# Gated cross-attention and grouped FFN on one core: masked products behind the first product, a four-slot weight group, and an edited head

## The diff under test

In the head: 41 warm-up transposes in place of 62; the second tile of x is issued on ScalarE's queue; the reciprocal square root has 10 steps in place of 12 (the shift is folded into a multiplication by -0.5, the second refinement is shorter); the statistics and the square root of the next batch are separate, and the latter stands behind the low parts of the keys; the first projection takes all high weights before the low ones; the output weights are split later. In the FFN, for quads 3 to 21 of the first pass (`long_group_b`): masked products between product 1 and product 6, group B has four slots (S1, G1, S3, U1) and waits for product 4, group C has one (S4), and GpSimd makes the weight sums ahead of the low parts of group B.

```diff
--- before.py
+++ after.py
@@ -28,7 +28,7 @@
 UNITS = PASSES * PAIRS
 QUADS = 2 * UNITS
 UNIT_TILES = TOKENS // P
-WARM_UP = 62
+WARM_UP = 41
 WARM_BETWEEN = 8
 SLICE = P // HALF_G
 STACK = 4 * HALF_E
@@ -37,6 +37,7 @@
 W_G0, W_S2, W_U0, W_S1, W_G1, W_S3, W_U1, W_S4 = range(8)
 GROUP_A, GROUP_B, GROUP_C = slice(0, 3), slice(3, 6), slice(6, 8)
 GROUP_A_LATER = slice(0, 2)
+GROUP_B_LONG, GROUP_C_SHORT = slice(3, 7), slice(7, 8)
 
 T1, T4, T3, T2, X00, X10, X11 = range(7)
 GATE, UP, DIFF = range(3)
@@ -45,9 +46,8 @@
 EPS = 1e-5
 NEG_INF = -1e9
 RSQRT_SEED = float(0x5F3759DF)
-REFINE = 2
 CUBIC = 0.375 ** 0.5
-NORM_STEPS = 4 + 4 * REFINE
+NORM_STEPS = 10
 ROUTE_STEPS = (1, 5, 6)
 
 ORDER = (X00, T2, X10, T1, T3, T4, X11)
@@ -66,6 +66,11 @@
 def early_tiles(q):
 
     return 0 if q <= 2 or q == QUADS - 1 else 2
+
+
+def long_group_b(q):
+
+    return 3 <= q < QUADS // 2
 
 
 def late_sum(q):
@@ -163,7 +168,7 @@
         var_eps = always("var_eps", [P, NT], F32)
         newton = always("newton", [P, NT], F32)
         rstd = always("rstd", [P, NT], F32)
-        seed = always("seed", [P, NT], I32)
+        seed = always("seed", [P, NT], F32)
         scrap = always("scrap", [P, 1], F32)
         stats_2 = always("stats_2", [P, ST, 6], F32)
         mv_2 = always("mv_2", [P, ST, 2], F32)
@@ -422,8 +427,7 @@
 
         @block.sync
         def _(sp):
-            for t in range(ST):
-                sp.dma_start(xres[:, t, :], x_tiles[:, t, :]).then_inc(s_x0[t], 16)
+            sp.dma_start(xres[:, 0, :], x_tiles[:, 0, :]).then_inc(s_x0[0], 16)
 
             def weight(m):
 
@@ -758,6 +762,12 @@
             def group_a(quad):
                 return GROUP_A if quad.first_pass else GROUP_A_LATER
 
+            def group_b(quad):
+                return GROUP_B_LONG if long_group_b(quad.q) else GROUP_B
+
+            def group_c(quad):
+                return GROUP_C_SHORT if long_group_b(quad.q) else GROUP_C
+
             def wd_low(u, j):
                 pool.wait_ge(s_wd_hi, 2 * u + j + 1)
                 hi, lo = wd_of(u)
@@ -787,10 +797,12 @@
                     weight_low(after, 0, group_a(after))
                     if q == 2:
                         act_low(quads[1], 1)
-                    weight_low(after, 1, GROUP_B)
-                    if 3 <= q < QUADS - 2:
+                    if 3 <= q < QUADS - 2 and long_group_b(q + 1):
                         weight_sums(quads[q + 2])
-                    weight_low(after, 2, GROUP_C)
+                    weight_low(after, 1, group_b(after))
+                    if 3 <= q < QUADS - 2 and not long_group_b(q + 1):
+                        weight_sums(quads[q + 2])
+                    weight_low(after, 2, group_c(after))
                     if q == 1:
                         act_low(quads[0], 1)
                     if q < 3:
@@ -804,6 +816,7 @@
 
         @block.scalar
         def _(eng):
+            eng.dma_start(xres[:, 1, :], x_tiles[:, 1, :]).then_inc(s_x0[1], 16)
             nc.scalar.preload_act_table(ACT.Exp)
             eng.dma_start(gains_raw[:], gains).then_inc(s_gains, 16)
             eng.dma_start(inv_raw[:], inv_map).then_inc(s_small, 16)
@@ -899,8 +912,6 @@
                 if part.first:
                     context_keys_hi(b)
                     context_values_hi(b)
-                    for j in range(2):
-                        weight_hi(3, j)
 
                 def key_hi(j):
                     hi_of(s_k, s_k_hi, 2 * b + j + 1, kt_hi[:, 2 * j:2 * j + 2, S:KEYS], bank[2 + j][:])
@@ -912,7 +923,10 @@
                 if part.route:
                     x2_whole(r, 4)
                 key_hi(1)
-                if not part.first:
+                if part.first:
+                    for j in range(2):
+                        weight_hi(3, j)
+                else:
                     context_keys_hi(b)
                 if part.stack:
                     soft_exp(b - 3)
@@ -1085,8 +1099,12 @@
                 if q == 2:
                     act_high(quads[1], 1)
                 if after and q >= 1:
-                    eng.wait_ge(s_m7, q + 1)
-                    weight_high(after, 1, GROUP_B)
+                    if long_group_b(q + 1):
+                        eng.wait_ge(s_m4, q + 1)
+                        weight_high(after, 1, GROUP_B_LONG)
+                    else:
+                        eng.wait_ge(s_m7, q + 1)
+                        weight_high(after, 1, GROUP_B)
                 if q == 0:
                     first_sum(after)
                 if q == 1:
@@ -1099,7 +1117,7 @@
                     down_weights(UNITS - 1)
                 if after:
                     eng.wait_ge(s_m3, q + 1)
-                    weight_high(after, 2, GROUP_C)
+                    weight_high(after, 2, GROUP_C_SHORT if long_group_b(q + 1) else GROUP_C)
                 if quad.j == 1:
                     act_high(quad, 0)
                 eng.wait_ge(s_c12, q + 1)
@@ -1126,16 +1144,16 @@
             def rsqrt_of_variance(step, variance, y, width):
 
 
-                v, z, bits = var_eps[:, 0:width], newton[:, 0:width], seed[:, 0:width]
-                w = bits.bitcast(F32)
+                v, z, w = var_eps[:, 0:width], newton[:, 0:width], seed[:, 0:width]
                 step(nc.vector.tensor_scalar(v, variance, EPS, None, ALU.add))
-                step(nc.vector.tensor_scalar(bits, v.bitcast(I32), 1, None, ALU.logical_shift_right))
-                step(nc.vector.tensor_scalar(y.bitcast(I32), bits, -1.0, RSQRT_SEED, ALU.mult, ALU.add))
-                for _ in range(REFINE):
-                    step(nc.vector.tensor_tensor(z, y, y, ALU.mult))
-                    step(nc.vector.scalar_tensor_tensor(out=z, in0=z, scalar=CUBIC, in1=v, op0=ALU.mult, op1=ALU.mult))
-                    step(nc.vector.scalar_tensor_tensor(out=w, in0=z, scalar=1.25 / CUBIC, in1=z, op0=ALU.subtract, op1=ALU.mult))
-                    step(nc.vector.scalar_tensor_tensor(out=y, in0=w, scalar=1.875, in1=y, op0=ALU.add, op1=ALU.mult))
+                step(nc.vector.tensor_scalar(y.bitcast(I32), v.bitcast(I32), -0.5, RSQRT_SEED, ALU.mult, ALU.add))
+                step(nc.vector.tensor_tensor(z, y, y, ALU.mult))
+                step(nc.vector.scalar_tensor_tensor(out=z, in0=z, scalar=CUBIC, in1=v, op0=ALU.mult, op1=ALU.mult))
+                step(nc.vector.scalar_tensor_tensor(out=w, in0=z, scalar=1.25 / CUBIC, in1=z, op0=ALU.subtract, op1=ALU.mult))
+                step(nc.vector.scalar_tensor_tensor(out=y, in0=w, scalar=1.875, in1=y, op0=ALU.add, op1=ALU.mult))
+                step(nc.vector.tensor_tensor(z, y, y, ALU.mult))
+                step(nc.vector.scalar_tensor_tensor(out=w, in0=z, scalar=-0.5, in1=v, op0=ALU.mult, op1=ALU.mult))
+                step(nc.vector.scalar_tensor_tensor(out=y, in0=w, scalar=1.5, in1=y, op0=ALU.add, op1=ALU.mult))
 
             def norm_stats(t0, t1):
                 for t in range(t0, t1):
@@ -1146,6 +1164,8 @@
                 for t in range(t0, t1):
                     last = nc.vector.bn_aggr(mv[:, t, :], stats_x[:, t, :])
                 step(last)
+
+            def norm_rsqrt(t0, t1):
                 rsqrt_of_variance(step, mv[:, t0:t1, 1], rstd[:, t0:t1], t1 - t0)
 
             def keep_moments(t0, t1):
@@ -1337,7 +1357,6 @@
                 if part.first:
                     dve.wait_ge(s_x1_in, 16)
                     norm_stats(ST, 3 * ST)
-                    keep_moments(ST, 3 * ST)
 
                 def key_lo(j):
                     at = slice(2 * j, 2 * j + 2)
@@ -1350,6 +1369,8 @@
                         lo_of(s_x2_hi, s_x2_lo, 2 * r + j + 1, ot_lo[:, at, :], bank[4 + j][:], ot_hi[:, at, :])
                 key_lo(1)
                 if part.first:
+                    norm_rsqrt(ST, 3 * ST)
+                    keep_moments(ST, 3 * ST)
                     norm_apply(1)
                 if part.stack:
                     route_groups(b - 3)
@@ -1407,6 +1428,7 @@
                 if part.first:
                     dve.wait_ge(s_xr, 16)
                     norm_stats(3 * ST, NT)
+                    norm_rsqrt(3 * ST, NT)
                     dve.wait_ge(s_moment_t, 1)
                     keep_moments(3 * ST, NT)
                     constants()
@@ -1428,6 +1450,7 @@
 
             dve.wait_ge(s_ident, 1)
             norm_stats(0, ST)
+            norm_rsqrt(0, ST)
             norm_apply(0)
             weight_lo(0, 0)
             norm_lo(0)
@@ -1630,9 +1653,15 @@
                                            lambda k: xnt_hi[:, k, :], lambda k: xnt_lo[:, k, :], range(DT))
                     if arriving:
                         pairs = [(w[:, k], xnt_hi[:, k, :]) for k in range(DT) for w in w_e]
+                        if lands == 0:
+                            pairs = [(w[:, k], xnt_hi[:, k, :]) for w in w_e for k in range(DT)]
                         pairs += [(w_e[0][:, k], xnt_lo[:, k, :]) for k in range(DT)]
                     for n, (stationary, moving) in enumerate(pairs):
```

(28 more changed lines are left out.)

## The computation

```python
xn = layernorm(x)                                   # x: 8 x 256 x 512
k, v = concat([ctx, xn @ wk.T]), concat([ctx, xn @ wv.T])
x = x + tanh(g0) * (softmax((xn @ wq.T) @ k.T / sqrt(512)) @ v) @ wo.T
h = layernorm(x)
scores = softmax(h @ gate_w.T)                      # 64 experts
topk_w, topk_idx = top_k(scores, 8)
w_e = zeros.at[topk_idx].add(topk_w)
flat = w_e[:, inv_map]                              # 8 groups of 8
scalar = flat.sum(-1)
soft = softmax(where(flat == 0, -1e9, flat))
xg = h[:, None] + einsum('ngi,ghi->ngh', soft, mask_up_w)
g, u = einsum('ngh,gih->ngi', xg, gate_proj_w), einsum('ngh,gih->ngi', xg, up_proj_w)
d = einsum('ngi,ghi->ngh', silu(g) * u, down_proj_w)
x = x + tanh(g1) * einsum('ng,ngh->nh', scalar, d)
```

## Where the time went without the edit

| | |
|---|---|
| time, median of 3 runs | 1050.77 us (1050.33 to 1052.12) |
| profiled execution: its time | 1049.79 us |
| profiled execution: its span | 1048.0 us |
| TensorE (PE) busy | 1039.9 us, 99% |
| VectorE (DVE) busy | 753.6 us, 72% |
| GpSimd (POOL) busy | 621.9 us, 59% |
| ScalarE (ACT) busy | 391.1 us, 37% |
| DMA | 117.21 MB, mean 112 GB/s |
| chain that ended last, PE's share | 91% |

### Its profile

One profiled execution on the slowest core, in us unless ns is written; L12 is line 12 of the kernel. 1 busy time (PEld: TensorE's weight loads), 2 busy tenths in 40 slices (PEclk: granted clock), 3 DMA queues, 4 the chain that ended last, 5 costly groups with the idle time before them and its releaser, 6 DMA issues.

```text
span 1048.0 us, 14551 instructions
## 1 busy us (share of the span) xinstructions
PE 1039.9 (99%) x5382; PEld 888.4 (85%) x5382; DVE 753.6 (72%) x1331; ACT 391.1 (37%) x653; POOL 621.9 (59%) x547
## 2 busy tenths in 40 slices
PE   9999999999999999999999999999999999999998
PEld 9889988998988788888888878888888888888887
DVE  7875766687578798788789998766666566566565
ACT  5334324444434434243344424233333333333331
POOL 3012102223335987678789978768777777767661
PEclk9999999999999999999999999999999999999999
DMA  9233324457886305114232543692221120221202
GB/s 331 84 102 101 91 81 112 132 161 152 271 262 215 106 29 75 68 58 65 67 103 91 92 134 119 224 268 98 94 76 57 68 76 28 76 76 48 76 28 81
DMA packets 117431, 117.21 MB, mean 112 GB/s; under 512 B 21297, under 2 KB 98673, under 8 KB 117361
## 3 DMA queue, kind: packets, MB, share of 16 engines
q1 hardware_dynamic: 116928, 116.12, 38.0%
q10 hardware_dynamic: 432, 0.17, 0.1%
HBM read 84.58 MB, written 31.69 MB: 111 GB/s over the span
## 4 chain that ended last, share of the span: by engine, by line
PE 91%; DMA 2%; DVE 2%; POOL 1%; SPq 1%; ACT 1%; issue 0%; DVEq 0%; POOLq 0%; ACTq 0%
PE bank L1836 39%; PE bank L85 36%; PE bank L1639 7%; PE bank L1842 4%; PE bank L1850 2%; DMA x2l<-ot_lo 1%; POOL sums_lo L744 1%; DMA token_sums_l<-sums_lo 1%; PE bank L1658 1%; PE bank L1821 1%; SPq L497 1%; PE bank L1715 1%; DVE a_stack L1466 0%; SPq L491 0%; ACT probs L954 0%
## 5 line engine op out<-in xcount | busy, mean ns | idle before, releaser
L1836 PE MATMUL bank<-x2t,wgu_hi 128*128 128x512 f32 x1144 | 353.0, 390 | 0.0
L718 POOL TENSOR_TENSOR wgu_lo<-wgu_raw,wgu_hi 128x768 fp32r<-128x768 f32 (+2 forms) x143 | 221.3, 1555 | 83.2 <-ACT wgu_hi L881 80.8
L1836 PEld LDWEIGHTS bank<-x2t,wgu_hi 128*128 128x128 f32 x1144 | 214.8, 188 | 44.4
L1836 PE MATMUL bank<-x2t,wgu_lo 128*128 128x512 f32 x572 | 224.1, 392 | 0.8 <-DVE tmp L1533 0.8
L881 ACT CAST wgu_hi<-wgu_raw 128x512 fp32r<-128x512 f32 (+1 forms) x129 | 93.6, 727 | 222.2 <-PE bank L1842 185.4
L1482 DVE TENSOR_TENSOR xres<-xres,bank 128x512 f32<-128x512 f32 x175 | 119.8, 684 | 46.8 <-PE bank L85 46.0
L85 PE MATMUL bank<-wd_hi,at_second 128*128 128x512 f32 x336 | 130.7, 389 | 0.0
L1836 PEld LDWEIGHTS bank<-x2t,wgu_lo 128*128 128x128 f32 x572 | 107.5, 188 | 23.6 <-issue 1.6
L690 POOL TENSOR_TENSOR kt_lo<-ctxt_raw,kt_hi 128x256 fp32r<-128x256 f32 x32 | 24.6, 800 | 132.2 <-ACT kt_hi L889 132.2
L85 PE MATMUL bank<-wd_hi,at_first 128*128 128x512 f32 x256 | 99.8, 390 | 0.3 <-DVE xres L1482 0.3
L1475 DVE TENSOR_TENSOR tmp<-tmp,scalars 128x512 f32<-128x512 f32 x88 | 88.5, 1005 | 3.5 <-DMA scalars<-scals 0.6
(11 more groups left out here) (232 smaller groups left out, 2267.3 us busy)
## 6 DMA issues: line engine op xcount, KB each, us to landing
wgu_raw<-in_w_gate_up SPq DMA_DIRECT2D x43, 512.0 KB, 4.1
wd_raw<-in_w_down SPq DMA_DIRECT2D x22, 512.0 KB, 5.1
a_stacks<-a_stack SPq DMA_DIRECT2D x22, 192.0 KB, 1.9
a_stack<-a_stacks SPq DMA_DIRECT2D x22, 192.0 KB, 4.0
ctxt_raw<-in_ctx_t SPq DMA_DIRECT2D x8, 512.0 KB, 11.6
ctx_raw<-in_ctx SPq DMA_DIRECT2D x8, 512.0 KB, 7.6
x<-x_raw SPq DMA_DIRECT2D x8, 512.0 KB, 8.4
sums_raw<-x SPq DMA_DIRECT2D x16, 256.0 KB, 3.7
```

The costliest lines, as they stand in the source:

```text
L718: last = nc.gpsimd.tensor_tensor(wgu_lo[:, part], raw_of(quad)[:, part], f32(wgu_hi[:, part]), ALU.subtract)
L1836: last = nc.tensor.matmul(out_bank[:], stationary, moving, start=begins and n == 0, stop=n == len(pairs) - 1, skip_group_check=True)
```

## Measured

Run time went up by 2.6%.

The changed kernel takes 1077.36 us (median of 4 runs, 1075.81 to 1079.84), the kernel before 1050.55 us (median of 4 runs on the same chip): a ratio of 1.0257, 95% interval 1.0229 to 1.0285. It is slower by 2.6%, about 27 us.

What follows compares the result with a forecast made beforehand. It took TensorE, busy for 99% of the span, to bound the kernel. From 1050.8 us, -2.9 for the head and +0.2 for the quads gave 1048.1 us, range 1045.8 to 1050.6.

Steps and rivals of the forecast that it cites:

- The quads, put at +0.2 us: Quads 3 to 21: moved products delay the second sum, free where VectorE is behind, else using up slack; +0.2 us over 19 quads.
- 0.43 us slack: In the quad shown, the stack ends at 450.12 us, 0.43 us before the soft products want it.
- The strongest way to the slower side: Stack about 0.7 us later in most of 19 quads, each waiting some 0.3 us: +5.7 us, 1053.6 us; slower 0.08.
- Nothing is taken away in quads 3 to 21; products change places.: Quads 3 to 21: TensorE's work is only reordered, none of it removed; no size of its own.
- The head, put at -2.9 us: Head: 2.05 us from the warm-up, VectorE's chain and the second tile, plus the wait before the scores; about -2.9 us.
- The warm-up: Start of the head: with 21 of 62 transposes gone, TensorE gains 1.35 us until the vector chain limits.
- The wait of 0.81 us: Head, before the scores: TensorE's 0.81 us wait goes, as the next batch's square-root steps now stand behind the keys.
- the -0.7 us from VectorE's chain: Head: two steps dropped from the vector chain give 0.4 us, the second tile on a second queue 0.3 us.
- I expect no new DMA wait.: After the head gain: weights and context arrive early enough, so no new DMA wait was expected.

## Afterwards

### Why the prediction was wrong

The forecast was 1048.1 us and faster. The kernel took 1077.36 us against 1050.55. The main cause is the quad part of the change: alone it took 1069.4 us against 1049.9 (+19.5 us). Inside it the moved masked products carry most: alone, without the new weight groups, they took 1065.1 us (+15.1 us); the new groups alone took 1057.1 us (+7.1 us). The second cause is a stop of TensorE in the attention, set off by the head part, which alone took 1057.0 us (+7.0 us). 19.5 and 7.0 make 26.5 of the 26.8 us, but that they fit so closely is in part chance. The stop differs from execution to execution (1049.0 to 1061.7 us over ten runs of the head alone), and in the profiled executions the changed kernel had lost 11.7 us when quad 2 began, the head alone 6.6 us.

**The quads, put at +0.2 us.** This is the step that failed by most. It held that a second sum delayed by product 6 costs nothing where VectorE is behind and uses up a 0.43 us slack elsewhere, in all +0.2 us. The chain was seen rightly: VectorE takes the second sum ahead of the stack, the sum needs product 6, and product 6 now ends 0.95 us later. That it is this order on VectorE was shown by turning it round: with the mask and the subtraction ahead of the second sum, the moved products took 1048.9 us in place of 1065.1. What was mis-sized is the price of being late, in two terms. First, VectorE was not behind often enough: with the products moved alone, its idle time ahead of the second sum grew from 8.9 to 23.7 us over the 19 quads, 0.8 us each. Second, the stack was priced at the length it had before, 3.8 us in the quad from which the 0.43 us were read. But its steps work in SBUF, and half a microsecond later they lay behind GpSimd's instructions: the subtraction took 1.16 us in place of 0.29 in that quad and the stack 4.5 us, and over the 19 quads the subtraction took 910 ns in place of 518 in the mean, while the other two steps of the stack changed by under 0.1 us. Together 0.8 + 0.4 - 0.4 = 0.8 us a quad, an estimate from these rows with the slack of one quad, and 15.1 us over 19 quads is 0.8 us. That GpSimd's instructions are what stretches the steps is read from the traces; no run took them away. The row that hinted at it stood in the trace of the kernel before: the same cast took 1.37 us in one quad and 0.36 us in the next, with GpSimd at work in the first. The strongest way to the slower side used this chain too, with 0.3 us a quad and 1053.6 us in all, and the chance of slower, 0.08, was far too low for a path with 0.43 us of slack and a neighbour that can stretch it by a microsecond.

**"Nothing is taken away in quads 3 to 21; products change places."** The new weight groups got no term at all, and where GpSimd's work goes was not looked at. With the sums first, the low parts of four slots and of one slot follow each other as one block of 3.5 us, just when VectorE multiplies and scales in SBUF: the multiplication took 2.56 us where it needs 0.69 in one quad, the scaling 1.54 us in the mean in place of 1.12. The new groups alone cost 7.1 us. In the whole change VectorE is late by this already: its idle time ahead of the second sum was 9.2 us (8.9 before). That fits with the two parts costing less together (19.5 us) than 15.1 and 7.1 added, but it was not tested by itself.

The Trainium skill ("SBUF — State Buffer", section "SBUF: two separate sides") says that VectorE and GpSimd contend for one pair of SBUF ports, that VectorE needs it in its two-port modes or with two inputs from SBUF, and that who comes first keeps it for a whole instruction while the other stands still. The trace agrees where it can show it: instructions with two SBUF inputs stretch to the end of GpSimd's, the second sum, which reads a PSUM bank, stays at 684 to 687 ns, and in one quad of the kernel with the products moved alone the three steps of the stack ended 0.1 to 0.4 us behind the ends of GpSimd's three instructions. The cast, which has one input, stretched as well (1.23 us, 0.35 undisturbed); no row shows which mode it ran in. By that rule a step that arrives just behind the start of GpSimd's instruction can lose that instruction's length, an estimate of up to 1.3 us from this trace (two of them took 2.60 us); the forecast lacked it.

**The head, put at -2.9 us.** Three terms, two of them right in size. The warm-up was to give 1.35 us, and the first transposes of x began at 8.58 us in place of 9.89, 1.31 us earlier. Some of that is chance: in each execution the warm-up transposes start 0.21 us apart at first and 0.11 us apart later, and the switch came at 4.65 us in the profiled execution of the kernel before and at 6.72 us in that of the changed one. So 41 of them still took 7.06 us against 8.37 us for 62, and in four other kernels with the head of before the first transposes began at 9.93 to 11.34 us and the masked products of quad 0 at 307.9 to 308.9 us, against 9.89 and 308.3. The wait of 0.81 us ahead of the first scores went as well; they began at 27.41 in place of 29.59. But the -0.7 us from VectorE's chain did not come. With the second tile on another queue VectorE could start on the first at 4.27 us, where it had started at 3.52, and the tiles were normalised at 8.65 us in place of 8.70: two steps fewer paid for the later start. An earlier end would hardly have helped, as the 41 transposes ended at 8.74 us. And a new wait of 0.61 us for the low parts of the next batch's tokens took some back, so that 1.4 us were left at 38 us. Nor did that reach the end: with the stop in the attention cut to 1.1 us, the masked products came 1.5 us earlier in quad 0 (306.85 against 308.31) and 0.3 us earlier in quad 2 (340.81 against 341.13), and the time was 1050.1 us against 1050.0. Where in quads 0 and 1 it was lost is only partly seen: the weight loads waited 1.1 us for a stack (0.3 before) and 0.7 us for low parts of weights (0.3 before).

**"I expect no new DMA wait."** Wrong, and at a place that the change does not touch. In the kernel before, ScalarE already waited 3.8 us for the store of the low parts of x in the seventh iteration of the attention, and TensorE for 0.3 us behind it. In the changed kernel this store took 16.1 us in place of 5.1, TensorE stood still for 10.6 us, and for the first 4 us of work behind that the granted clock was at its lower level (0.50). With the head alone the same was seen (12.5 us, a stop of 6.4 us; 1057.0 us), and with the store of the scalars and all that follows it held until the store had landed it was 7.0 us, a stop of 1.1 us and 1050.1 us. So traffic issued behind the store makes it late. The scalars go out in 4-byte pieces (8 KB took 13.5 us in the kernel before and 14.5 us in the changed one), and they are the suspect. The hold delayed the next context load too, and no run separates the two, but the packets of the changed kernel do in part: from 243 to 245 us 1,908 of 2,091 packets were under 512 bytes, from 245 to 253 us only 85 packets moved, none of 2 KB or more, and the large packets of the context load came after the store had landed at 253.3 us. Why the end of the store falls into this slow stretch with the changed head, and ahead of it with the old one, though it is issued 2 us earlier, stays open.

### What to carry to other kernels

When work is moved on the engine that bounds the kernel, read the list of each engine that waits for it. The masked products came earlier here, but VectorE's list had the second sum ahead of the stack, and the sum reads the product that now came later: the stack got later too. Turn that list round together with the move; here it was worth 16 us (1065.1 to 1048.9). And price a helper's delay not by its old durations but by what it will run into: look up in the trace which instructions of VectorE vary in length (0.36 or 1.37 us for one cast), and see which of GpSimd's stand beside the long ones.

### What was not expected of the hardware

- The 512 KB store of the low parts in the seventh iteration took 5.0 to 5.7 us in the five kernels that issued it at 238.7 to 240.0 us, and 12.5 and 16.1 us in the two that issued it at 236.4 and 237.2 us. Issued at 236.2 us, with the store of the scalars and what follows it held back, it took 7.0 us.
- An 8 KB store in 4-byte pieces took 11.7 to 14.5 us. In the changed kernel its pieces moved within about 2 us, and for 8 us behind them the core's DMA engines moved 5 GB/s.
- Two tiles of 256 KB issued on two queues landed at 4.2 and 4.4 us; issued one behind the other on one queue they landed at 3.4 and 4.5 us. The first weights were issued 0.5 us earlier in the kernel with two queues, and no run separates the two.
- A stop of 10.6 us costs more than itself: matmuls of 512 columns, 0.23 us apart before, were 0.43 us apart until 259 us, at a granted clock of 0.50. Over these 4 us that is about 2 us, an estimate from the two distances.
- The warm-up transposes at the start went from 0.21 us to 0.11 us apart at a moment that differed between executions, also of the same head: at 4.65, 4.80, 6.49, 7.32 and 7.62 us with the head of before, at 6.70, 6.72 and 7.84 us with the new one.
